# A fused unfold, linear-attention and expert kernel: norms and attention kept channel-major, statistics spread by PE products

## The diff under test

Attention and both norms stay channel-major. Instead of turning the block to tokens, a centring product is made at full width (`center_h`, `center_hh`, `center_g`), ScalarE squares it, and per tile of 112 tokens a product with the squares as weights and two or four columns as data (`stat_a`, `stat_b`, which hold 1/64) gives the mean square with tokens on the partitions (`var_a_`, `mean_sq`, `var_c_`). After the power on GpSimd, `spread` makes for each tile and image a product of that column, broadcast over 64 columns, with the identity, so that PSUM holds the factor for all channels; this is done four times for a block (`spread_u`, `spread_h`, `spread_g`, `spread_y`). VectorE multiplies with it. The transposes of the normed blocks and the token-major steps of GpSimd go; only two GpSimd additions per block stay, beside the four powers. Denominators come out with heads on the partitions, epsilon added by one more product, and `inv_channels` is a product instead of a transpose. `w2` and `expert_h1` are single f32 products, and the high and low parts go. Passes of ScalarE over two neighbouring PSUM banks replace two passes (`gate_tanh`, `relu1`, `low_k`, `copy_v`), and `gate_pixels` takes two units at once. The gate choice is made for two blocks at once in 18 steps (4 chains in place of 8). The gates of steps 5 to 8 are spread by products (`gate_rows`) and copied out of PSUM by ScalarE; those of 1 to 4 still go through DRAM. The last transposed result is copied by ScalarE in place of a VectorE addition. All engine orders and PSUM bank choices are new; the raw `w2` weights and pack part 0 and the second block's pixels are loaded ahead of the first block's pixels.

```diff
-                    pe.wait_ge(h1_low_set, s)
-                last_term = len(PART_TERMS) - 1
-                for term, (weights, data) in enumerate(PART_TERMS):
-                    w, src = w2_parts[weights][:, m * P:(m + 1) * P], h1_parts[s % 2][data][:, 0:n]
-                    if m < 4:
-                        for img in range(2):
-                            mm = pe.matmul(bank(W2_B[s - 1][2 * m + img], n), w[half(img)], src[half(img)],
-                                           start=(term == 0), stop=(term == last_term))
-                            if term == last_term:
-                                mm.then_inc(s_done, 1)
-                    else:
-
-                        mm = pe.matmul(bank(W2_B[s - 1][8], n), w, src, start=(term == 0), stop=(term == last_term))
-                        if term == last_term:
-                            mm.then_inc(s_done, 2)
+                w, src = w2_w[:, m * P:(m + 1) * P], h1[s % 2][:, 0:n]
+                if m < 4:
+                    for img in range(2):
+                        pe.matmul(bank(W2_B[s - 1][m] + img, n), w[half(img)], src[half(img)], start=True,
+                                  stop=True).then_inc(s_done, 1)
+                else:
+                    pe.matmul(bank(W2_B[s - 1][4], n), w, src, start=True, stop=True).then_inc(s_done, 1)
...
-            def tokens_a(r):
+            def center_h(r):
                 nt, tw, n = size(r)
                 if r == 1:
                     pe.wait_ge(pack_loaded[2], 16)
                 pe.wait_ge(h_set, r)
+                pe.matmul(bank(XC_B[r - 1], n), cst("center"), h_ring[r % H_SLOTS][:, 0:n], start=True,
+                          stop=True).then_inc(xc_done, 1)
+
+            def var_a_(r):
+
+                nt, tw, n = size(r)
+                pe.wait_ge(sqa_set, r)
+                pe.wait_ge(xc_set, r)
+                dst = ps[0:tw, XC_B[r - 1], STAT:STAT + 4 * nt].rearrange("p (a k i) -> p a k i", a=2, i=2)
                 for k in range(nt):
-                    mm = pe.matmul(ps[0:tw, XT_B[r - 1], k * P:(k + 1) * P], h_ring[r % H_SLOTS][:, k * tw:(k + 1) * tw],
-                                   cst("center"), start=True, stop=True)
-                mm.then_inc(xt_done, 1)
-
-            def channels_u(r):
-                pe.wait_ge(utok_set, r)
-                to_channels(U_B[r - 1], u_tok, r).then_inc(ut_done, 1)
+                    mm = pe.matmul(dst[:, :, k, :], sq_a[r % 2][:, k * tw:(k + 1) * tw],
+                                   cst("stat_a").rearrange("p (a i) -> p a i", a=2), start=True, stop=True)
+                mm.then_inc(vara_done, 1)
+
+            def spread(b, src, s, done):
+
+                nt, tw, n = size(s)
+                for k in range(nt):
+                    for img in range(2):
+                        g = 2 * k + img
+                        mm = pe.matmul(ps[half(img), b, k * tw:(k + 1) * tw], src[0:tw, g:g + 1].to_broadcast([tw, C]),
+                                       ident[0:tw, 0:tw], start=True, stop=True)
+                        if k == nt - 1:
+                            mm.then_inc(done, 1)
+
+            def spread_u(r):
+                pe.wait_ge(rstdu_set, r)
+                spread(SU_B[r - 1], rstd_u[r % 2], r, su_done)
+
+            def spread_h(r):
+                pe.wait_ge(rstdh_set, r)
+                spread(SH_B[r - 1], rstd_h[r % 2], r, sh_done)
...
                 pe.wait_ge(kvm_set, image_of(t) + 1)
+                if t == 1:
+                    pe.wait_ge(setup_dve, SETUP_DEN)
+                span = P // NT_MAX
                 for k in range(nt):
-                    mm = pe.matmul(ps[0:tw, DEN_B[t - 1], 2 * HEADS * k:2 * HEADS * (k + 1)],
-                                   q_ring[t % Q_SLOTS][:, k * tw:(k + 1) * tw], k_m[image_of(t)][:, :], start=True,
-                                   stop=True)
-                mm.then_inc(den_done, 1)
+                    dst = ps[span * k:span * (k + 1), DEN_B[t - 1], 0:tw]
...
             def inv_channels(t):
                 nt, tw, n = size(t)
-                pe.wait_ge(invs_set, t)
-                to_channels(INV_B[t - 1], inv_spread, t).then_inc(invc_done, 1)
+                pe.wait_ge(inv_set, t)
+                rows = P // NT_MAX * nt
+                for k in range(nt):
+                    mm = pe.matmul(bank(INV_B[t - 1], N)[:, k * tw:(k + 1) * tw], cst("expand", k * P, (k + 1) * P)[0:rows],
+                                   inv[t % 2][0:rows, 0:tw], start=True, stop=True)
+                mm.then_inc(invc_done, 1)
             def out_proj(t):
                 nt, tw, n = size(t)
                 pe.wait_ge(qs_set, t)
                 pe.wait_ge(kvo_set, image_of(t) + 1)
+                pe.matmul(bank(WO_B[t - 1], n), kv_o[image_of(t)][:, :], q_s[t % 2][:, 0:n], start=True,
+                          stop=True).then_inc(wo_done, 1)
+
+            def stat_b(b, src, s):
+
+                nt, tw, n = size(s)
                 for k in range(nt):
-                    mm = pe.matmul(ps[0:tw, WO_B[t - 1], k * P:(k + 1) * P], q_s[:, k * tw:(k + 1) * tw],
-                                   kv_o[image_of(t)][:, :], start=True, stop=True)
-                mm.then_inc(wo_done, 1)
-
...
+            def spread_g(t):
+                pe.wait_ge(rmsb_set, t)
+                spread(SG_B[t - 1], rms_b[t % 2], t, sg_done)
+
+            def center_hh(t):
+
+                nt, tw, n = size(t)
+                pe.wait_ge(hh_set, t)
+                pe.matmul(bank(WC_B[t - 1], n), cst("center"), hh[:, 0:n], start=True, stop=False)
+
+            def center_g(t):
+
+                nt, tw, n = size(t)
+                pe.wait_ge(g_set, t)
+                pe.matmul(bank(WC_B[t - 1], n), cst("center"), g_b[t % 2][:, 0:n], start=False, stop=True).then_inc(wc_done, 1)
+
+            def var_c_(t):
+                pe.wait_ge(sqc_set, t)
+                pe.wait_ge(wc_set, t)
+                stat_b(WC_B[t - 1], sq_c, t).then_inc(varc_done, 1)
+
+            def spread_y(t):
+                pe.wait_ge(rstdc_set, t)
+                spread(SY_B[t - 1], rstd_c[t % 2], t, sy_done)
...
+            def gate_rows(f, ep):
+
+                nt, tw, n = size(f)
+                pe.wait_ge(gatesc_set, f)
+                for img in range(2):
+                    pe.matmul(bank(GS_B[f - 1][ep] + img, n), cst("spread", ep * P, (ep + 1) * P)[half(img)],
+                              gates_c[f % 2][half(img), 0:n], start=True, stop=True).then_inc(gs_done, 1)
             def expert_h1(f, ep):
                 nt, tw, n = size(f)
                 if f == 1 and ep == 0:
-                    pe.wait_ge(ew1_high_set, 1)
-                    pe.wait_ge(ew1_low_set, 1)
-                pe.wait_ge(y_high_set, f)
-                pe.wait_ge(y_low_set, f)
-                for term, (weights, data) in enumerate(PART_TERMS):
-                    for img in range(2):
-                        mm = pe.matmul(bank(H1_B[f - 1][2 * ep + img], n),
-                                       ew1_parts[weights][half(img), ep * P:(ep + 1) * P],
-                                       y_parts[f % 2][data][half(img), 0:n],
-                                       start=(term == 0), stop=(term == len(PART_TERMS) - 1))
-                        if term == len(PART_TERMS) - 1:
-                            mm.then_inc(fh1_done, 1)
+                    pe.wait_ge(raw_loaded["ew1"], 16)
...
                 if g == 0:
-                    act.wait_ge(setup_act, SETUP_B2)
-                act.wait_ge(s_done, 10 * (s - 1) + (10 if u == UNITS - 1 else u + 1))
+                    act.wait_ge(setup_act, 1)
+                act.wait_ge(s_done, UNITS * (s - 1) + (2 * m + 2 if m < 4 else UNITS))
                 if g >= TH_SLOTS:
-                    act.wait_ge(gated_set, g - TH_SLOTS + 1)
-                act.activation(th[g % TH_SLOTS][:, 0:n], bank(W2_B[s - 1][u], n), ACT.Tanh,
-                               bias=b2_half[:, u // 2:u // 2 + 1], scale=0.5).then_inc(th_set, 1)
+                    act.wait_ge(w3_done, 2 * (g - TH_SLOTS + 1))
+                b, dst = W2_B[s - 1][m], th[g % TH_SLOTS]
+                if m < 4:
+                    act.activation(pair(dst, n), ps[:, b:b + 2, 0:n], ACT.Tanh, bias=b2_half[:, m:m + 1],
+                                   scale=0.5).then_inc(th_set, 1)
+                else:
+                    act.activation(dst[:, 0:n], bank(b, n), ACT.Tanh, bias=b2_half[:, m:m + 1],
+                                   scale=0.5).then_inc(th_set, 1)
...
+            def gate_rows_copy(f, ep):
+
                 nt, tw, n = size(f)
-                k = E * (f - 1) + j
-                act.wait_ge(fh1_done, k + 1)
-                if k >= 4:
-                    act.wait_ge(fh2_done, 2 * (k - 3))
-                act.activation(f1[k % 4][:, 0:n], bank(H1_B[f - 1][j], n), ACT.Relu,
-                               bias=cst("eb1")[:, j // 2:j // 2 + 1]).then_inc(f1_set, 1)
```

(178 more changed lines are left out.)

1187 lines of the change are left out of this document (503 added, 684 removed), and 8 rows, old and new, of the table W2_B.

## The computation

```python
t = unfold3x3(x)                                   # [B, 3136, 576]
h1 = relu(t @ W1 + b1)
s = sigmoid(h1 @ W2 + b2)
h = (t * s) @ W3 + b3                              # [B, 3136, 64]
h = concatenate([cls_tok, h], axis=1)              # 3137 tokens

u = layernorm(h)                                   # hn below
q, k, v = split(rmsnorm(u, w_norm1) @ w_qkv)       # 8 heads of 8
q, k = elu(q) + 1, elu(k) + 1
kv = einsum('bnhd,bnhm->bhdm', k, v)
z = 1 / (einsum('bnhd,bhd->bnh', q, k.sum(1)) + 1e-6)
att = einsum('bnhd,bhdm,bnh->bnhm', q, kv, z) @ w_out + b_out
h2 = u + att
h = h + h2 + rmsnorm(h2, w_norm2)

y = layernorm(h)
rh = relu(y @ router_w1 + router_b1)
p = softmax(rh @ router_w2 + router_b2)            # 6 experts, the top 2 are taken
g = softmax(top2(p))
f1 = relu(y @ expert_w1 + expert_b1)
f2 = relu(f1 @ expert_w2 + expert_b2)
out = h + sum over the 2 experts of g * (f2 @ expert_w3 + expert_b3)
```

## The kernel as it stood

| quantity | value |
|---|---|
| time, median of 3 runs | 262.48 us (262.33 to 264.35) |
| profiled execution, its own time | 262.42 us |
| span of its slowest core in the profile | 260.5 us (cores 253.7 to 260.5) |
| mean granted TensorE clock of that core | 0.945 |
| PE busy | 224.2 us (86%), 1624 instructions |
| VectorE busy | 179.7 us (69%), 479 instructions |
| ScalarE busy | 138.0 us (53%), 308 instructions |
| GpSimd busy | 121.8 us (47%), 101 instructions |
| chain that ended last | PE 48%, VectorE 14%, issue 11%, DMA 10%, GpSimd 7%, ScalarE 6% |

### Its profile

One profiled execution on the slowest core, in us unless ns is written; L12 is line 12 of the kernel. 1 busy time (PEld: TensorE's weight loads), 2 busy tenths in 40 slices (PEclk: granted clock), 3 DMA queues, 4 the chain that ended last, 5 costly groups with the idle time before them and its releaser, 6 DMA issues.

```text
span 260.5 us, 5020 instructions; the slowest of 8 cores (253.7 to 260.5 us)
## 1 busy us (share of the span) xinstructions
PE 224.2 (86%) x1624; PEld 122.3 (47%) x1624; DVE 179.7 (69%) x479; ACT 138.0 (53%) x308; POOL 121.8 (47%) x101
## 2 busy tenths in 40 slices
PE   2999989998999999599968968998987666899783
PEld 1356346544567556365644634763524143335231
DVE  1167546824567849779799957588899993985644
ACT  2267377936589719457684664444434544045220
POOL 0111676006410789999786282208988671032000
PEclk9999999999999999889999997999999955799898
DMA  6945230235005003000040280095810027929141
GB/s 151 264 166 169 90 134 3 67 129 190 4 3 195 4 0 107 3 0 0 4 109 3 67 165 4 3 193 118 162 30 15 22 74 145 196 58 203 48 107 53
DMA packets 11837, 22.50 MB, mean 86 GB/s; under 512 B 964, under 2 KB 9380, under 8 KB 11812
## 3 DMA queue, kind: packets, MB, share of 16 engines
q1 hardware_dynamic: 11812, 22.19, 33.5%
HBM read 20.43 MB, written 1.76 MB: 85 GB/s over the span
## 4 chain that ended last, share of the span: by engine, by line
PE 48%; DVE 14%; issue 11%; DMA 10%; POOL 7%; ACT 6%; SPq 1%; DVEq 0%; POOLq 0%; ACTq 0%
PE ps L434 7%; DMA x_tile<-x_rows 7%; PE ps L454 6%; PE ps L474 6%; PE ps L658 4%; DVE gh L1439 4%; PE ps L649 4%; PE ps L635 3%; DMA gate_sp<-gates_d 3%; POOL rms_b L1014 3%; ACT th L790 2%; PE ps L490 2%; PE ps L666 2%; PE ps L514 2%; PE ps L524 2%
## 5 line engine op out<-in xcount | busy, mean ns | idle before, releaser
L1151 DVE SCALAR_TENSOR_TENSOR gated<-th,x_tile 128x448 f32<-128x448 f32 (+1 forms) x72 | 40.1, 596 | 9.7 <-ACT th L790 9.2
L790 ACT ACTIVATE th<-ps,b_half 128x448 f32<-128x448 f32 (+1 forms) x72 | 38.0, 597 | 9.6 <-PE ps L454 8.2
L1439 DVE SCALAR_TENSOR_TENSOR gh<-ps,eb_neg,gate_sp 128x448 f32<-128x448 f32 (+1 forms) x48 | 27.8, 617 | 12.8 <-DMA gate_sp<-gates_d 4.6
L956 ACT ACTIVATE f<-ps,packed 128x448 f32<-128x448 f32 (+1 forms) x48 | 25.7, 586 | 20.6 <-PE ps L649 10.8
L434 PE MATMUL ps<-x_tile,packed 128*64 128x448 f32 (+1 forms) x128 | 27.7, 561 | 7.2 <-DMA packed<-pack 4.8
L474 PE MATMUL ps<-gated,packed 128*64 128x448 f32 (+1 forms) x128 | 26.8, 525 | 0.2 <-DVE gated L1151 0.2
L1014 POOL TENSOR_TENSOR rstd_u<-var_u,exponent 112x8 f32<-112x8 f32 (+1 forms) x8 | 12.3, 1534 | 31.0 <-DVE var_u L1171 30.9
L658 PE MATMUL ps<-gh,packed 128*64 128x448 f32 (+1 forms) x96 | 23.2, 571 | 2.1 <-DVE gh L1439 1.9
L649 PE MATMUL ps<-f,packed 64*64 64x448 f32 (+1 forms) x192 | 21.2, 527 | 2.1 <-ACT f L956 1.1
L1023 POOL TENSOR_TENSOR h_low<-h,h_high 128x448 fp32r<-128x448 f32 (+1 forms) x8 | 8.3, 1032 | 24.2 <-ACT h_high L778 17.5
L434 PEld LDWEIGHTS ps<-x_tile,packed 128*64 128x64 f32 x128 | 9.5, 154 | 19.7 <-issue 9.5
(11 more groups left out here) (149 smaller groups left out, 505.6 us busy)
## 6 DMA issues: line engine op xcount, KB each, us to landing
gate_sp<-gates_d SPq DMA_DIRECT2D x12, 672.0 KB, 7.8
x_tile<-x_rows SPq DMA_DIRECT2D x6, 672.0 KB, 6.4
x_tile<-x_rows SPq DMA_DIRECT2D x6, 560.0 KB, 5.0
gate_sp<-gates_d SPq DMA_DIRECT2D x4, 339.0 KB, 5.0
x_tile<-x_rows SPq DMA_DIRECT2D x4, 336.0 KB, 3.4
out<-out_t SPq DMA_DIRECT2D x12, 112.0 KB
packed<-pack SPq DMA_DIRECT2D x1, 630.0 KB, 12.0
gate_sp<-raw_weights SPq DMA_DIRECT2D x1, 320.0 KB, 8.3
```

The costliest lines, as they stand in the source:

```text
L790: act.activation(th[g % TH_SLOTS][:, 0:n], bank(W2_B[s - 1][u], n), ACT.Tanh, bias=b2_half[:, u // 2:u // 2 + 1], scale=0.5).then_inc(th_s ...
L956: act.activation(f1[k % 4][:, 0:n], bank(H1_B[f - 1][j], n), ACT.Relu, bias=cst("eb1")[:, j // 2:j // 2 + 1]).then_inc(f1_set, 1)
L1151: dve.scalar_tensor_tensor(by_tile(gated[g % GATED_SLOTS][:, 0:n]), by_tile(th[g % TH_SLOTS][:, 0:n]), 1.0, x_view(s, u), ALU.add, ALU.mul ...
L1439: dve.scalar_tensor_tensor(gh[k % 4][:, 0:n], bank(H2_B[f - 1][j], n), eb2_neg[:, j:j + 1], gate_sp[f % 2][:, j % 2 * (E // 2) + j // 2, 0 ...
```

## Expected

PE was taken to bound the kernel through the middle: 103 us out and 150 in, 47 more, counted as 38, gave PE 262 us, about 251 at the better clock, plus 17 idle: 268 us, range 256 to 280.

## Measured

The kernel now needs 17.1% more time.

The kernel after takes 307.2 us (median of 4 runs, 307.05 to 307.47) against 262.4 us before, a ratio of 1.171 (95% interval 1.168 to 1.174): 44.8 us slower. The forecast said slower, at 268 us with a range of 256 to 280; the measured time lies far outside it. Some executions of these kernels come out several per cent longer, with a lower granted clock on the cores of one die; they are left out of all comparisons.

A forecast was written before the change was run, and what follows sets the result against it.

The forecast's parts named there:

- the first term of the sum: Split products on PE: 74 us of group time removed, 64 plain f32 pairs at 0.87 us, 56 us, added.
- the overlap factor: All PE groups add to 272 us against a union of 224.2, so 0.82 of 47 us more counts, 38 us.
- other added work: On PE: spreads 29, statistics 18, centring and output 28, inverse 7, gate rows 10, denominators 2 us; turns 16, transposes 13 out.
- the clock: PE nearly always fed, granted clock near 1.0 instead of 0.945 on average, making 262 us of PE work about 251.
- idle time: PE's idle 36 us falls to about 17: start, tail, few chains; shorter gate chains, gates skipping DRAM, freer VectorE pay.
- The strongest way to the other side: Small products pack tighter, PE work grows only 20 us, late idle mostly goes: about 253 us; faster by over 1% 0.22.
- two largest terms: In the PE sum: split products, 74 us removed, and 64 plain f32 pairs, 56 us added.

## Review

### Why the prediction was right in its direction and wrong in its size

The main cause of the 44.8 us is PE work that the change adds to an engine that was already the bound. PE is busy 284.2 us in place of 224.2, and the mean granted clock rose from 0.945 to 0.985, so at full clock the work grew from 212 to 280 us (busy time times clock). The norms' factors and statistics are the larger part of the loss: with the four sets of spreading products left out the kernel took 289.2 us in place of 307.2, and with the three sets of statistics products left out as well 276.8 us (one run each). That is 30.4 us of the 44.8. Another 6.0 us is the change from three fp32r products to one f32 product: with the split put back the kernel took 301.2 us. What is left, some 8 us if these add up, was not taken apart by a run, but the traces close the sum. Each PE instruction is counted from its start to the next one's start (or to its own end where PE then idles), so that nothing is counted twice. The products that were fp32r went from 46.6 to 52.1 us, 5.5 more. The spreads came to 24.2 us, the statistics to 18.1, the three centring products and the wide output product to 25.8, the products that spread the gates to 9.9 and the inverse products to 8.0, together 86.0; the token turns and per-tile output products (14.4), the transposes (11.0) and 1.5 us of the denominators went. The products that both kernels share took 4.6 us less. That is 60.0 us more PE time, and PE's idle time fell by 15.2 us, from 36.3 to 21.1, which leaves the 44.8 us (spans of 260.5 and 305.3 us).

Point by point:

1. That PE is mostly the bound, so that freeing VectorE, ScalarE and GpSimd buys little, was right in the main. Their busy times fell by 44.4, 13.5 and 55.5 us, and the chain that ended last went from 48% to 91% PE. What it could buy was PE's idle time, which fell by 15 us; no run shows how much of that is the relief and how much the new engine orders.

2. The step that failed is the first term of the sum, the price of the split products: the fp32r products were priced by group busy time at 74 us, and 56 us of f32 pairs were put in their place, a gain of 18 us, 15 after the overlap factor. The runs showed a loss of about 6 us of PE busy: 224.2 to 230.4 us when the kernel before got f32 products, 284.2 to 277.8 us when the kernel after got the split ones back. That is an error of 21 us. The rows of the timeline of the kernel before show why:

```profile
35.78 0.45 PE L454 MATMUL ps<-h_high,w_high 64*128 64x448 f32 x2
36.07 0.37 PE L454 MATMUL ps<-h_high,w_low 64*128 64x448 f32 x2
36.28 0.37 PE L454 MATMUL ps<-h_low,w_high 64*128 64x448 f32 x2
36.48 0.37 PE L454 MATMUL ps<-h_high,w_high 64*128 64x448 f32 x2
36.68 0.38 PE L454 MATMUL ps<-h_high,w_low 64*128 64x448 f32 x2
36.89 0.37 PE L454 MATMUL ps<-h_low,w_high 64*128 64x448 f32 x2
37.19 2.48 PE L434 MATMUL ps<-x_tile,packed 128*64 128x448 f32 x12
```

Each row of two products (one term of a pair) is reported as 0.37 us long (the first 0.45), but the next one starts 0.20 or 0.21 us later (0.29 after the first row and 0.30 after the last, where the kind of product changes). The reported lengths overlap nearly by half. Only the distance between starts is PE time: 36.48 to 37.19, 0.71 us for a pair of three terms at full width. By group time the same was priced at 74 us over 56 pairs of full width (64, of which 16 are of half size), 1.32 us each. The f32 pair was overpriced too, but less: 56 us over 56 pairs, 1.00 us each, against 0.85 us by starts in the kernel after and 0.80 in the kernel before. The distance of a single fp32r term to an f32 pair is 0.205 to 0.85, a factor of 4.1. The Trainium skill, in "FP8 and Floating Point Precision", section "TensorE Precision Notes", says that true FP32 takes 4 passes through the array; the trace agrees with that ratio. Three terms cost 0.71 against 0.85 us, somewhat more than three quarters, as the starts are further apart where the kind of product changes.

3. The overlap factor of 0.82 (union by sum of all PE groups) was drawn out of the same mistake. It was that low because the three terms stand in separate groups whose reported times overlap with each other: 74 us by groups are 46.6 us by starts. Without them it is 0.90 in the kernel before (177.6 of 198 us), and in the kernel after, where all groups add to 316.5 us against a union of 284.2, it is 0.90 again. On the net 65 us of other added work that were forecast (94 in, 29 out) that is worth 5 us.

4. The group times of the new products were sized well: spreads 29 us forecast and 27.8 measured, statistics 18 and 20.1, f32 pairs 56 and 55.6 (27.1 + 7.4 + 21.1), centring and wide output product 28 and 29.3, gate rows 10 and 10.6, inverse products 7 and 8.6.

5. That the clock comes back to near 1.0 was right for the clock itself, 0.985 on the core shown, with 1.00 from 50 to 170 us, and too high for what it is worth. The forecast took 11 us off all PE work, the added work too; the products that both kernels share took only 4.6 us less.

6. PE's idle time was to fall from 36 to about 17 us: it fell to 21.0, of which 9.9 us are the wait for the first pixels, so this missed by 4 us.

The errors add up: 268 us forecast, 21 for the fp32r term, 6 for the other products (59.1 us net by starts, 53 forecast; most of it the overlap factor), 6 for the clock and 4 for idle time make 305, the span of the profile. The strongest way to the other side that was named, PE work growing by only 20 us, was far from what happened. The range of 256 to 280 us was too narrow for a sum whose two largest terms both rested on overlapping group times.

What a statistics product costs is seen in the stretch where three spreads and a set of statistics stand in a row in the kernel after:

```profile
128.98 0.99 PE L492 MATMUL ps<-packed,rstd_u 112*64 112x112 f32 x16
129.80 0.94 PE L492 MATMUL ps<-packed,rms_b 112*64 112x112 f32 x16
130.56 0.94 PE L492 MATMUL ps<-packed,rstd_h 112*64 112x112 f32 x16
131.33 0.92 PE L460 MATMUL ps<-th,packed 128*64 128x448 f32 x4
132.18 0.95 PE L482 MATMUL ps<-packed,sq_a 128*112 128x4 f32 x8
132.99 0.24 PE L591 MATMUL ps<-packed,sq_c 128*113 128x2 f32 x1
```

Sixteen instructions of a spread, with 64 weight columns and 112 data columns each, take 0.76 to 0.82 us from start to start; four instructions, which are one f32 product for each of the two images, cost about 0.20 us. The eight instructions of a set of statistics have only 4 data columns each and still take 0.81 us (132.18 to 132.99), 0.10 us for one instruction: their cost is not in the data columns. The Trainium skill, in "TensorE: Matmul & The Clock Gate", section "LDWEIGHTS (loading the stationary operand)", gives P / 1.2 ns for loading P weight columns. For the 112 columns here that is 93 ns, an estimate from that page. The 0.10 us between starts agrees with it; the length that the trace reports for one of these weight loads does not, it is 178 ns. No run varied the weight columns, so that the weight load sets this spacing is not shown.

### What to carry to other kernels

Price PE work by the distance between starts in a timeline, not by group busy time or mean length: for the fp32r products here they gave 46.6 and 74 us, and a factor that squeezes group times into the union hides which of them it comes from. A change that moves work from three engines with room onto the one that is the bound pays with most of its PE time; here four sets of 56 products that only copy a column over channels cost 21.6 us of PE busy and 18.0 us of time. Before replacing a three-term fp32r product by plain f32 for the sake of fewer instructions, compare three starts with one: here f32 was 0.10 to 0.15 us dearer per pair of 448 columns.

### What the runs showed of the hardware that was not expected

- fp32r products of 448 columns, two side by side in the halves of the array, start every 0.205 us while each is reported as 0.37 us; f32 pairs take 0.80 to 0.95 us from start to start.
- A product with 4 data columns and 112 weight columns costs about 0.10 us per instruction; a set of such statistics (0.81 us for four tiles) holds PE as long as a set of spreading products with 112 data columns (0.76 to 0.82 us).
- With the load order of the kernel before put into the kernel after, PE started 4.3 us sooner on the slowest core, but then waited 3.7 us with the loads in flight, the granted clock fell to half for 6.8 us, and that core ended where it had (305.4 against 305.3 us). Cores whose first such wait was 1.2 to 2.3 us kept the full clock and took 300.4 to 301.9 us.
